# Opening score banks with a ScalarE copy of the maxima instead of a matmul term, with shorter chains of key differences

**Profiler page.** One profiled execution on the slowest core, in us unless ns is written; L12 is line 12 of the kernel. 1 busy time (PEld: TensorE's weight loads), 2 busy tenths in 40 slices (PEclk: granted clock), 3 DMA queues, 4 the chain that ended last, 5 costly groups with the idle time before them and its releaser, 6 DMA issues.

```text
span 2607.4 us, 83310 instructions
## 1 busy us (share of the span) xinstructions
PE 2543.1 (98%) x35716; PEld 1509.4 (58%) x35716; DVE 1979.6 (76%) x3096; ACT 1655.1 (63%) x1656; POOL 2217.7 (85%) x1553
## 2 busy tenths in 40 slices
PE   7899999999999999999988999999999999999998
PEld 4346666666666666666533666666666666666654
DVE  5587777777777777777658777777777777777774
ACT  4366666666666666666656566666666666666666
POOL 1468999999999999999965799999999999999997
PEclk9999999999999999999999999999999999999999
DMA  6227888888888888888701788888888888888882
GB/s 204 61 66 164 184 184 184 185 184 183 185 185 184 185 184 184 185 185 183 154 9 33 142 174 180 181 180 179 181 180 180 179 181 179 180 181 179 179 179 43
DMA packets 144864, 424.45 MB, mean 163 GB/s; under 512 B 20072, under 2 KB 46184, under 8 KB 144112
## 3 DMA queue, kind: packets, MB, share of 16 engines
q0 software_dynamic: 107712, 374.39, 70.5%
q1 hardware_dynamic: 36784, 44.75, 6.2%
HBM read 16.41 MB, written 9.44 MB: 10 GB/s over the span
## 4 chain that ended last, share of the span: by engine, by line
PE 93%; DVE 3%; issue 2%; POOL 1%; ACT 1%; POOLq 0%; SPq 0%; DMA 0%; DVEq 0%
PE ps L1143 42%; PE ps L1132 35%; PE ps L1152 10%; PE ps L1302 2%; DVE mxp L927 2%; PE ps L1211 1%; PE ps L1196 1%; PE ps L1345 1%; PE ps L1330 1%; POOL arena L522 0%; PE ps L1278 0%; PE ps L1390 0%; DVE mxp L935 0%; POOL arena L632 0%; ACT arena L680 0%
## 5 line engine op out<-in xcount | busy, mean ns | idle before, releaser
L935 DVE TENSOR_REDUCE mxp<-ps 128x1 f32<-128x512 f32 x2448 | 1688.4, 691 | 467.5 <-PE ps L1152 426.9
L680 ACT ACTIVATE arena<-ps,bnd 128x1024 f32<-128x1024 f32 x1296 | 1438.8, 1114 | 781.1 <-PE ps L1132 730.9
L522 POOL TENSOR_TENSOR arena<-arena 128x1024 f32<-128x1024 f32 x576 | 1596.9, 2772 | 73.0 <-ACT arena L680 58.1
L1143 PE MATMUL ps<-arena,vals 64*64 64x512 f32 x10368 | 1400.5, 590 | 0.0
L1152 PE MATMUL ps<-arena,QM 64*64 64x512 f16 x5184 | 976.3, 378 | 15.3 <-DVE mxp L927 8.0
L1132 PE MATMUL ps<-arena,KD 64*64 64x512 f16 x7488 | 893.2, 376 | 0.3
L1132 PE MATMUL ps<-arena 64*64 64x512 f16 x8064 | 848.6, 376 | 1.8 <-ACT arena L717 1.8
L541 POOL DMA_DIRECT2D accD<-arena x544 | 684.8, 1259 | 5.8 <-DMA accD<-arena 2.1
L1132 PEld LDWEIGHTS ps<-arena,KD 64*64 64x64 f16 x7488 | 420.6, 107 | 282.5 <-issue 222.5
L1143 PEld LDWEIGHTS ps<-arena,vals 64*64 64x64 f32 x10368 | 488.5, 133 | 115.6 <-issue 15.6
L1132 PEld LDWEIGHTS ps<-arena 64*64 64x64 f16 x8064 | 399.0, 107 | 199.9 <-issue 94.9
(11 more groups left out here) (138 smaller groups left out, 853.8 us busy)
## 6 DMA issues: line engine op xcount, KB each, us to landing
accD<-arena POOLq DMA_DIRECT2D x612, 512.0 KB, 5.6
accD<-accD POOLq DMA_DIRECT2D x34, 512.0 KB, 6.9
arena<-arena POOLq DMA_DIRECT2D x68, 256.0 KB, 6.5
arena<-accD POOLq DMA_DIRECT2D x34, 512.0 KB, 9.3
arena<-arena SPq DMA_DIRECT2D x216, 64.0 KB, 3.6
arena<-in_x_rows SPq DMA_DIRECT2D x8, 816.0 KB, 9.9
f_scratch<-arena SPq DMA_DIRECT2D x32, 144.0 KB
f<-f_scratch SPq DMA_DIRECT2D x16, 288.0 KB, 4.7
```

The costliest lines, as they stand in the source:

```text
L522: nc.gpsimd.tensor_tensor(accA[:, n % 2, :], accA[:, n % 2, :], E[:, 0, at:at + 2, :].rearrange("p s c -> p (s c)"), ALU.add).then_inc(add ...
L680: nc.scalar.activation(E[:, :, slot_of(n, p), :], ps[:, S_BANK + 2 * buf:S_BANK + 2 * buf + 2, :], ACT.Exp, scale=bnd[:, 6:7]).then_inc(e_ ...
L935: nc.vector.reduce_max(flat(mxp[:])[:, 2 * v + t:2 * v + t + 1], ps[:, MX_BANK + t, :], AX.X).then_inc(mx_free, 1)
L1143: a = nc.tensor.matmul(ps[C * t:C * t + C, ACC_BANK + r, :], V[rows, p, t, :], E[rows, t, slot_of(n, p), :], start=(p == 0), stop=(p == NP ...
```

**Timings so far.**

| what | value |
|---|---|
| time, median of 3 | 2608.95 us |
| profiled execution: its time, its span | 2609.13 us, 2607.4 us |
| PE busy | 2543.1 us (98%) |
| DVE busy | 1979.6 us (76%) |
| ACT busy | 1655.1 us (63%) |
| POOL busy | 2217.7 us (85%) |
| chain of waits, by engine | PE 93%; DVE 3%; issue 2% |
| L680, the exponential, 128x1024 | 1296 times, mean 1114 ns |
| L1132, scores, the `one16` term | 1440 matmuls |
| L1132, scores, other terms | 7488 + 8064 matmuls |

**Computes.**

```python
# x: (2, 64, 96, 96) float32
h = group_norm1(x, n1_g, n1_b)
f = dwconv(h, w3, b3) + dwconv(h, w5, b5) + dwconv(h, w7, b7)
g = sigmoid(conv1x1(f, gate_w, gate_b))
x = x + conv1x1(f * g, proj_w, proj_b)
h = group_norm1(x, n2_g, n2_b)
N = H * W                                    # 9216 pixels, C = 64
q = conv1x1(h, q_w, q_b).reshape(B, C, N).transpose(0, 2, 1)
k = conv1x1(h, k_w, k_b).reshape(B, C, N)
v = conv1x1(h, v_w, v_b).reshape(B, C, N).transpose(0, 2, 1)
attn = softmax(einsum('bnc,bcm->bnm', q, k) * C ** -0.5, axis=-1)
out = einsum('bnm,bmc->bnc', attn, v)
return x + out.transpose(0, 2, 1).reshape(B, C, H, W)
```

**Change tried.** Fewer pairs are computed by difference (18 of 36 instead of 26): pairs p with p % 4 of 1 or 2, and pairs 2 and 3. The others open a bank. From pair 4 on, apart from pair 24 (RESTART) in blocks with j > 0, such a pair has no `one16` term: ScalarE copies the maxima row of QS, times ONE * C, into both banks of the pair (`seed`) behind the exponential of pair p-2, and the three score terms accumulate onto it, waiting for `seeded`. Per block this is 15 copies, 16 where j is 0. The difference tensors shrink to 256 columns for every chunk of keys and are made in place in T, GpSimd computing them in pieces of 128 columns; the low parts of the keys that open a bank are computed for every chunk. `negm` is widened to 128 columns, of which the matmuls read 64, and `widen_maxima` moves to the end of the loop body.

```diff
--- before.py
+++ after.py
@@ -59,7 +59,7 @@
 FOLD_AFTER = (2, 4, 6)
 NFOLD = len(FOLD_AFTER)
 NORMALIZE_AFTER = 15
-CHAIN = 8
+DIFF = CH // 2
 RECS = 8
 QK_TOP = 2.0 ** 14
 
@@ -152,10 +152,10 @@
         one16 = sb("one16", [P, P], F16)
         QM = sb("QM", [P, 2, CH], F16)
 
-        KD = sb("KD", [P, (NCH // 2 + 1) * 2 * P + NCH // 2 * CH], F16)
+        KD = sb("KD", [P, NCH * DIFF], F16)
         mxp = sb("mxp", [P, NQT, 2 * NCH])
         m4 = sb("m4", [P, NQT])
-        negm = sb("negm", [P, NQT, C], F16)
+        negm = sb("negm", [P, NQT, P], F16)
 
         accD = sb("accD", [P, 2, 2, 2 * CH])
         accS = accD[:, 0, 0, 0:CH]
@@ -170,7 +170,6 @@
 
         V = vals[:].rearrange("p (t h c) -> p t h c", h=2, c=C)
         T = E[:, 0, 0:4, :]
-        TD = E[:, 0, 4:8, :]
         gs = E[:, 1, 0:4, :]
         QH, QL, KH, KL = QQ[:, 0, :], QQ[:, 1, :], KK[:, 0, :], KK[:, 1, :]
 
@@ -242,6 +241,7 @@
         nm_ready = sem("nm_ready")
         mb_ready = sem("mb_ready")
         m_ready = sem("m_ready")
+        seeded = sem("seeded")
         s_ready = sem("s_ready")
 
         e_ready = sem("e_ready")
@@ -299,19 +299,24 @@
 
         def by_difference(p):
 
-            return p in (2, 3) or p >= GP and p % CHAIN not in (0, 3)
+            return p in (2, 3) or p >= GP and p % GP in (1, 2)
 
         def difference_cols(chunk):
 
-            if chunk % 2:
-                return slice(0, CH)
             return slice(2 * P, 4 * P) if chunk == 0 else slice(P, 3 * P)
 
-        def kd_cols(chunk):
-
-            first = chunk // 2 * (2 * P + CH) + chunk % 2 * 2 * P
-            at = difference_cols(chunk)
-            return slice(first, first + at.stop - at.start)
+        def is_seeded(j, p):
+
+            return p >= GP and not by_difference(p) and not (j and p == RESTART)
+
+        def seeds_in(j, p):
+            return sum(is_seeded(j, q) for q in range(p))
+
+        def seeds_before(b, j, p):
+            whole = b * (seeds_in(0, NPAIR) + (NBLK - 1) * seeds_in(1, NPAIR))
+            if j:
+                whole += seeds_in(0, NPAIR) + (j - 1) * seeds_in(1, NPAIR)
+            return whole + seeds_in(j, p)
 
         def pair0(b, j):
 
@@ -622,30 +627,36 @@
                     pool.wait_ge(hi_ready, n + 1)
                     nc.gpsimd.tensor_tensor(QL[:, cols], T[:, c % 4, :], QH[:, cols], ALU.subtract).then_inc(lo_ready, 1)
 
+                def difference(c, at, of_c, of):
+
+                    return nc.gpsimd.tensor_tensor(T[:, c % 4, at * P:(at + 1) * P], T[:, c % 4, at * P:(at + 1) * P],
+                                                   T[:, of_c % 4, of * P:(of + 1) * P], ALU.subtract)
+
                 def keys_and_differences(c, chunk):
 
                     n = 2 * NCH * b + c
-                    lower, upper = slice(0, 2 * P), slice(2 * P, CH)
                     pool.wait_ge(t_ready, n + 1)
                     pool.wait_ge(hi_ready, n + 1)
                     if chunk:
-                        nc.gpsimd.tensor_tensor(TD[:, c % 4, lower], T[:, c % 4, lower], T[:, (c - 1) % 4, upper], ALU.subtract)
-                    nc.gpsimd.tensor_tensor(TD[:, c % 4, upper], T[:, c % 4, upper], T[:, c % 4, lower], ALU.subtract
-                                            ).then_inc(diff_ready, 1)
-                    if chunk % 2 == 0:
-                        by_pair = "p (k i) -> p k i"
-                        own = slice(0, 2) if chunk == 0 else slice(0, 4, 3)
-                        cols = slice(chunk * CH, (chunk + 1) * CH)
-                        nc.gpsimd.tensor_tensor(KL[:, cols].rearrange(by_pair, k=GP)[:, own, :],
-                                                T[:, c % 4, :].rearrange(by_pair, k=GP)[:, own, :],
-                                                KH[:, cols].rearrange(by_pair, k=GP)[:, own, :], ALU.subtract)
+                        difference(c, 1, c - 1, 3)
+                    if chunk == 1:
+                        difference(c - 1, 3, c - 1, 1).then_inc(diff_ready, 1)
+                    a = difference(c, 2, c, 0)
+                    if chunk:
+                        a.then_inc(diff_ready, 1)
+                    by_pair = "p (k i) -> p k i"
+                    own = slice(0, 2) if chunk == 0 else slice(0, 4, 3)
+                    cols = slice(chunk * CH, (chunk + 1) * CH)
+                    nc.gpsimd.tensor_tensor(KL[:, cols].rearrange(by_pair, k=GP)[:, own, :], T[:, c % 4, :].rearrange(by_pair, k=GP)[:, own, :],
+                                            KH[:, cols].rearrange(by_pair, k=GP)[:, own, :], ALU.subtract)
 
                 def low_of_differences(c, chunk):
 
                     at = difference_cols(chunk)
                     cols = slice(chunk * CH + at.start, chunk * CH + at.stop)
                     pool.wait_ge(dh_ready, NCH * b + chunk + 1)
-                    nc.gpsimd.tensor_tensor(KL[:, cols], TD[:, c % 4, at], KD[:, kd_cols(chunk)], ALU.subtract).then_inc(lo_ready, 1)
+                    nc.gpsimd.tensor_tensor(KL[:, cols], T[:, c % 4, at], KD[:, chunk * DIFF:(chunk + 1) * DIFF], ALU.subtract
+                                            ).then_inc(lo_ready, 1)
 
                 for c, (which, chunk) in enumerate(QK_CHUNKS):
                     if which:
@@ -708,7 +719,7 @@
                 act.wait_ge(m4_done, n + 1)
                 if n:
                     act.wait_ge(mb_ready, n)
-                nc.scalar.activation(negm[:], m4[:].unsqueeze(2).to_broadcast([P, NQT, C]), ACT.Copy, scale=-M_ROW
+                nc.scalar.activation(negm[:], m4[:].unsqueeze(2).to_broadcast([P, NQT, P]), ACT.Copy, scale=-M_ROW
                                      ).then_inc(nm_ready, 1)
 
             def place_maxima(n):
@@ -717,6 +728,15 @@
                 nc.scalar.activation(QS[:, n % 2, 2, :].rearrange("p (q r i) -> p r q i", q=NQT, r=2),
                                      ps[:, S_BANK:S_BANK + 2, 0:NQT * C].rearrange("p r (q i) -> p r q i", q=NQT), ACT.Copy
                                      ).then_inc(m_ready, 1)
+
+            def seed(b, j, p):
+
+                n = blk(b, j)
+                act.wait_ge(m_ready, n + 1)
+                act.wait_ge(e_ready, NPAIR * n + p)
+                at = S_BANK + 2 * (p % 2)
+                nc.scalar.activation(ps[:, at:at + 2, :], QS[:, n % 2, 2, :].unsqueeze(1).to_broadcast([P, 2, CH]), ACT.Copy,
+                                     scale=ONE * C).then_inc(seeded, 1)
 
             def attend(b, j):
                 n = blk(b, j)
@@ -726,12 +746,15 @@
                     exponentials(n, p)
                     if p == RESTART - 1 and j:
                         copy_row_sums(n - 1, S_BANK)
-                    if p == NPAIR - 3 and j + 1 < NBLK:
-                        widen_maxima(n + 1)
+                    if p + 2 < NPAIR and is_seeded(j, p + 2):
+                        seed(b, j, p + 2)
                     if p == 1 and j:
                         move_pv(n - 1)
                     if p == RESTART + 2 and j:
                         add_bias(b, j - 1)
+                    if p == NPAIR - 3 and j + 1 < NBLK:
+                        widen_maxima(n + 1)
+
             def root(n):
                 act.wait_ge(var_ready, n + 1)
                 nc.scalar.activation(var[:, 1:2], var[:, 0:1], ACT.Sqrt).then_inc(root_ready, 1)
@@ -805,7 +828,7 @@
                                              bias=plus, scale=by).then_inc(t_ready, 1)
                         if i and before[0] == 1:
                             act.wait_ge(diff_ready, NCH * b + before[1] + 1)
-                            nc.scalar.activation(KD[:, kd_cols(before[1])], TD[:, (i - 1) % 4, difference_cols(before[1])], ACT.Copy
+                            nc.scalar.activation(KD[:, before[1] * DIFF:(before[1] + 1) * DIFF], T[:, (i - 1) % 4, difference_cols(before[1])], ACT.Copy
                                                  ).then_inc(dh_ready, 1)
                 place_maxima(blk(b, 0))
                 for j in range(NBLK):
@@ -1115,13 +1138,15 @@
                 par = j % 2
                 if peers is not None:
                     pe.wait_ge(e_ready, peers + 1)
+                if is_seeded(j, p):
+                    pe.wait_ge(seeded, seeds_before(b, j, p + 1))
                 keys = slice(p * P, (p + 1) * P)
                 of_hi, hi = KH, keys
                 if by_difference(p):
-                    at = kd_cols(p // GP).start + p % GP * P - difference_cols(p // GP).start
+                    at = p // GP * DIFF + p % GP * P - difference_cols(p // GP).start
                     of_hi, hi = KD, slice(at, at + P)
                 terms = ((of_hi[:, hi], 0), (KL[:, keys], 0), (of_hi[:, hi], 1), (one16[:], 2))
-                opens = not by_difference(p)
+                opens = not by_difference(p) and not is_seeded(j, p)
                 if not opens:
                     terms = terms[:3]
                 for k, (of, part) in enumerate(terms):
@@ -1171,7 +1196,7 @@
```

(2 more changed lines are left out.)

**Effect.** New time over old: 1.0137, so slower.

The changed kernel takes 2643.19 us (median of 3, 2640.99 to 2645.05) against 2608.95 us: 1.0137 times the time before, 95% interval 1.0117 to 1.0156, 34 us slower: clear of the noise, and less than 2%. The profiled execution has a span of 2640.7 us against 2607.4 us.

A forecast was written before the change was run, and what follows sets the result against it. PE matmuls were taken to pace the attention loop. Per block, 3.8 us of lateness less 1.5 us of saved terms gave 2.3 us, over 36 blocks +83 us, cut to +63 for overlap: 2672 us, range 2590 to 2735.

The forecast's parts named there:

- What the terms are worth: Attention loop on PE: one maxima term costs 0.215 us; dropping 7 per block over 36 blocks saves 54 us.
- That busy time would mislead: ScalarE in the loop: in sum it has room (exponentials wait 162.0 us in 500 us), but copies fall on neighbouring pairs.
- What a late start costs: Second copy of neighbouring pairs: scores ready after 4.44 us, due after 4.10, so 0.34 us late, six times a block: 2.0 us.
- The block edges: Accumulator move at p = 1 and maxima widening at p = 33, each behind a copy, release PE late: 1.8 us per block.
- 3.8 us: Loss per block before savings: 2.0 us of late rounds plus 1.8 us at the edges; less 1.5 us saved, 2.3 us.
- The sum: Whole kernel: 2.3 us per block over 36 blocks, +83 us, taken as +63 because some waits overlap: 2672 us.
- The prediction's strongest way to about 2570 us: Copies start and end quicker, lateness under 0.1 us, block ends hide theirs: about 40 us kept; faster overall had chance 0.17.
- GpSimd just under the pace: GpSimd in the attention loop: at 9 tenths busy and more, it stays just under the pace.

**Why the prediction was right in its direction and too high.**

**The cause.** The kernel became 34 us slower because the shorter chains put copies on neighbouring pairs. The two copies stand in one line on ScalarE, and the second is not done when PE is ready for the scores it opens. A round of four pairs gives up one maxima term, 0.215 us, and loses 0.26 us to that wait. With the same copies at half their length the kernel took 2569 us instead of 2643 us, and a round 6.89 us instead of 7.14 us. With full copies on the long chains, where none has a neighbour, it took 2570 us. The copies as such do not cost more than terms: on the short chains with all terms and no copies it took 2668.5 us, 25 us more than with the copies. What costs is the short chains, which open eight more pairs a block and so give the copies neighbours.

**What the terms are worth: right.** The prediction put a maxima term at 0.215 us of PE and the saving at 54 us. With short chains, all terms and no copies a block took 67.25 us against 65.52 us, eight terms more, 0.216 us each.

**That busy time would mislead: right.** ScalarE rose only to 82% busy and its exponentials still waited 239 us for scores over the span, but the two copies of a round fall close together. The steps from the start of the exponential ahead of the first copy to the scores behind the second were put at 4.44 us and measured 4.53 us: exponential and gap 1.20, copy to next exponential 0.97, exponential and gap 1.19, copy 1.03, restart of PE 0.14. The forecast had 1.16, 0.95, 1.16, 1.02 and 0.15; the gap, the 0.95 and the 0.15 came without a row of the trace, and these are the sizes that the runs show.

**What a late start costs: a little too high, with two misses that partly cancel.** The prediction had those scores due 4.10 us after the start of that exponential, from the trace of the kernel before, where a pair's look at the maxima and its scores start together, and so late by 0.34 us. In these rounds of the changed kernel the scores of every pair start at least 0.18 us behind PE's look at the maxima, with a copy or without, and those of the first opened pair come 2.55 us after the exponential instead of 2.38 us. So the second pair's scores are due after 2.55 + 1.72 = 4.27 us, and the 4.53 us are late by 0.26 us, which is what the loop loses (looks at 706.56, 708.28, 710.26). The steps were 0.09 us too short, the due time 0.17 us too early. That the distance costs nothing can be argued from the code: the look that PE does first uses the lower half of the rows, the scores begin with the upper half, and the two halves run side by side. By the Trainium skill, TensorEngine Tiling (Array Packing), section Key Properties, tiles operate independently, and different ones can load weights and multiply in parallel; the trace agrees, with four matmuls of 512 columns every 0.215 us.

**The block edges: wrong, and the largest miss.** The prediction put 1.8 us per block there, a figure for which it gave no row. It held that the move of the accumulators at pair 1 and the widening of the maxima at pair 33 stand behind a copy and release PE. At pair 1 none does: pair 3 is computed by difference and is not copied into, and from the exponential of pair 1 to that of pair 5 it takes 6.88 us before and 6.91 us after (763.61 to 770.52). At pair 33 the widening does stand behind a copy: from the exponential of pair 33 to that of the next pair 0 it takes 6.16 us instead of 5.75 us, though a term of 0.215 us is gone. That is 0.62 us of loss with the term counted, and 0.22 us of it is the wider tile: with 64 columns instead of 128 the way took 5.94 us, and the kernel 2636 us instead of 2643 us. So the edges cost about 0.65 us, not 1.8 us. A third place was not foreseen: around the restart, from the exponential of pair 21 to that of pair 25, it takes 8.47 us instead of 8.34 us. Together a block of the middle added 66.33 - 65.52 + 1.50 = 2.31 us, 1.56 us of it six late rounds, where 3.8 us were forecast; net it lost 0.81 us, not 2.3 us. Net, the six rounds lose only 6 x 0.04 = 0.24 us, as each has saved its term, and the end of the block 0.41 us.

**The sum.** The prediction was 2672 us, 63 us above the kernel before; measured were 34 us. Its own terms came to 83 us, and it took 20 us off because some of the waits would overlap. The runs show no such overlap as a separate effect: the terms were mis-sized, and the 20 us taken off without a figure brought the forecast nearer by luck. Nor does 36 x 0.81 = 29 us give the 33 us between the two profiled spans by itself. The last block of each image was taken to be like the others, but has no look at maxima: PE needs 1.51 us for a pair, and a round went from 6.24 to 6.92 us, about 5 us for each of these two blocks. Against that, what stands ahead of the first attention took 1.4 us less, and the gate, projection and Q, K and V stages between the two attentions 2.2 us less.

**The way to a faster kernel.** The prediction's strongest way to about 2570 us needed quicker copies and a lateness under 0.1 us. The copies were not quicker than estimated (1028 ns against 1.02 us), so it did not come. The Trainium skill, ScalarE: Activation LUTs, section What ACT_TABLE_LOAD costs, gives an ACTIVATE with immediate scale and bias 186 ns + 0.833 ns per column, 1039 ns for 1024 columns, and 93 ns of overlap between two back to back, by which the next would start after 946 ns, an estimate; the trace agrees within 25 ns, with 1028 ns and the next start 0.97 us after that of the copy.

**GpSimd just under the pace: right, and near.** In the changed kernel its DMAs cost exponentials 3.6 us in 500 us of the first image. With copies of half the columns, where blocks of the first image take 64.15 to 65.79 us, it was 17.3 us: there the accumulation is what stands next behind PE. In the second image all middle blocks of that kernel took 64.15 or 64.16 us, so there it did not show.

**What to carry to other kernels.**

Work moved to an engine with idle time is free only if it ends before the consumer's turn. Write down the steps between the release and the due time for the densest neighbours, not the average: here a lone copy was free within the block, and two in a row cost 0.26 us, less than the two terms they replaced (0.43 us) and more than the one term that the round had on the long chains. So compare with the arrangement that needs the fewest such steps: the same copies on the long chains gave 2570 us. Do the same sum for the blocks that differ (first, last, edges), since a stage in which the main engine has less to do has less time to hide the copy in.

**What was not expected of the hardware.**

A late start of the upper half of the rows did not reach the loop in full. Behind the restart the scores started 0.44 us after their look (745.32, 745.76), the next look came 0.26 us late, and the other 0.18 us stayed as a distance between look and scores in the pairs that followed (747.30, 747.48), at no cost in each of them: their looks stand 1.72 us apart. And ScalarE was no quicker into PSUM than out of it: 1028 ns for 128x1024 from SBUF to PSUM, 1015 ns for the move of the accumulators from PSUM to SBUF.
